# A perceiver layer on one core: cross-attention scores start without the ones of the value blocks, the first value blocks are copied by two engines, and GpSimd's work and its loads change places

## The chip, the cores and the metric

The kernel runs on one core of one Trainium2 chip. The metric is the device time of one execution in microseconds (us), lower is better.

## The reference

Input are 32 sequences of 64 rows with 256 features, and a context of which only the first 64 rows of each sequence can be seen (the cross-attention is causal). Three blocks follow one another, each with a residual:

```python
qp = layernorm(x) @ Wq.T                      # cross-attention, 16 heads of 16
k, v = split(latent_kv @ Wkv_expand.T)
attn = softmax(where(causal, q @ k.T / 4, min))
x = x + (attn @ v) @ Wout.T
x = x + attention(layernorm(x))               # 16 heads of 128, 4 kv heads, cosines on q and k
x = x + bitlinear(value * silu(gate))         # RMS norm, rows rounded to 8 bits, weights to -1, 0, 1
```

## The kernel before, in words

The 2048 rows are 16 tiles of 128 rows (two sequences each) and 4 chunks of 4 tiles. Everything is written by hand for each engine in program order, with semaphores between the engines: TensorE (PE), VectorE (DVE), ScalarE (ACT), GpSimd (POOL) and SyncE (SP), which issues nearly all loads. Phase 1 is the cross-attention, phase 2 the second attention, phase 3 the MLP. The change touches phase 1 alone.

In phase 1 each engine has a function phase_1(c, more) with a loop over the four tiles j of chunk c. For a tile, TensorE writes the scores of 16 heads into PSUM banks 0 and 1 (the causal mask at L1367, then q against a block-diagonal k at L1374), VectorE takes the maximum (L929) and subtracts it into SBUF (L931, semaphore p1_sh), ScalarE takes the exponential (L658), TensorE turns the probabilities (L392, a helper for all transposes), ScalarE copies them out (L645), TensorE multiplies them with the values (attend, L1284), VectorE divides by the sum (L888, L890), TensorE turns and projects (L1306), VectorE adds to the rows (L897). The sum comes from a column of ones that stands beside each head's values in vbd, the "value blocks": vbd is set to zero at L999 and its ones at L1001 and L1002, and the semaphore s_vone reaches 2 with the second of them. TensorE waited for that ahead of all of phase 1 (L1443). The values of a chunk land in PSUM banks 2 and 3 (v_front of TensorE, L1248), and ScalarE copies them into vbd in two pieces of 64 partitions (v_front of ScalarE, L626).

While chunk c is attended, chunk c+1 is prepared in the same loops. At j = 0 VectorE takes the mean and variance of its rows (L850, L856, then L858 and L865, semaphore s_mv). GpSimd raises the variance to the power -0.5 (inv_root, L486, semaphore s_rstd). At j = 1 VectorE waits for that (L944) and normalises the four tiles (L870, semaphore p1_hn), and TensorE makes the keys (k_front, L1237). At j = 2 TensorE turns the normalised rows, ScalarE copies the result as hT_hi (L633), and VectorE makes the rest hT_lo (low_half, L880). At j = 3 TensorE projects q from both (q_front, L1218 to L1220). The keys go to SBUF (kraw, L615), and SyncE spreads them with 16 small transfers into the block-diagonal form (spread_k, L427).

The weights of the second attention come in 20 pieces of 128 x 512 through two staging buffers. SyncE loads piece i (load_piece, L410) when piece i-2 has been used, and GpSimd splits it into a high and a low part (split, L494 and L496). SyncE works off its list in order: the pieces stand between spread_k, the context and the rows of later chunks. GpSimd works in order too: five pieces to a chunk, with the inverse root of a later chunk between them, behind which it waits until VectorE has normalised (wait on p1_hn at L510). The line numbers in the rows are those of the kernel before.

## Time and profile before

| what | us |
|---|---|
| three unprofiled executions | 504.55, 505.5, 512.32 (median 505.5) |
| profiled execution, its own time | 504.04 |
| span of the profiled execution, first to last instruction | 502.2 |
| TensorE busy | 475.7 |
| VectorE busy | 359.4 |
| phase 1, about | 13 to 117 |

The profile is of one execution. Its page gives busy time by engine and a chain of work that ended last. The timeline lists instructions in order of time, with equal ones that follow each other merged, and behind each the idle time of its engine and what ended it. A row of the chain of waits gives a start and how long that piece was the one that all else waited for.

### The profile page before, as it was taken

The page shows a single profiled execution, that of the slowest core. Times are in us where ns is not written, and L with a number is a line of the kernel's source. Part 1 is how long each engine was busy: PE and PEld are TensorE (multiplying, and loading weights), DVE is VectorE, ACT ScalarE, POOL GpSimd, SP SyncE. Part 2 cuts the span into 40 slices and gives each one's busy share as a digit, 9 for nine tenths or more (in the row PEclk, how much of TensorE's full clock was granted, in tenths as well). Part 3 has the DMA queues.
Part 4 walks back from the last instruction along what each step waited for, and adds up shares of the span by engine and source line. Part 5 has one row for each costly group of instructions (what it writes and reads, how often), then busy time and mean ns, then how long its engine had stood idle before and what let it go on. Part 6 is the DMA issues. An engine that isn't in the chain of part 4 may idle for free.

```text
span 502.2 us, 10118 instructions
## 1 busy us (share of the span) xinstructions
PE 475.7 (95%) x4151; PEld 358.9 (71%) x4160; DVE 359.4 (72%) x760; ACT 218.3 (43%) x336; POOL 198.1 (39%) x190
## 2 busy tenths in 40 slices
PE   8799999999879999999999999999999999977796
PEld 4576767777667787778787777778777777654454
DVE  5877787766487985458885655987556876689995
ACT  4666565640643222323232333232333323386796
POOL 4323444250000599999224000140300052237885
PEclk9999999999999999999999999999999999999999
DMA  4724233420240011111000000000000000001011
GB/s 118 210 40 151 53 103 69 139 65 1 75 157 1 8 41 52 50 43 33 1 1 1 2 1 0 1 1 1 0 1 2 1 1 0 1 10 34 28 37 64
DMA packets 21341, 20.08 MB, mean 40 GB/s; under 512 B 9136, under 2 KB 17200, under 8 KB 21296
## 3 DMA queue, kind: packets, MB, share of 16 engines
q1 hardware_dynamic: 20832, 18.98, 13.2%
q8 instruction: 33, 0.54, 0.5%
q10 hardware_dynamic: 464, 0.46, 0.4%
q14 instruction: 12, 0.10, 0.1%
HBM read 15.76 MB, written 2.10 MB: 36 GB/s over the span
## 4 chain that ended last, share of the span: by engine, by line
PE 82%; DVE 8%; issue 3%; ACT 3%; POOL 2%; DMA 1%; ACTq 0%; SPq 0%; POOLq 0%; DVEq 0%
PE psum L1218 16%; PE psum L1220 15%; PE psum L1219 15%; PE psum L392 7%; PE psum L1466 7%; PE psum L1574 7%; PE psum L1306 3%; PE psum L1284 3%; PE psum L1510 3%; PE psum L1374 2%; PE psum L1542 1%; ACT pT_sb L645 1%; DVE hid L1074 1%; DMA xres<-x 1%; PE psum L1367 1%
## 5 line engine op out<-in xcount | busy, mean ns | idle before, releaser
L1135 DVE TENSOR_REDUCE small<-psum 128x8 f32<-128x512 f32 x32 | 22.1, 690 | 66.3 <-PE psum L1574 66.3
L710 ACT CAST oT_hi<-psum 128x512 fp32r<-128x512 f32 x64 | 34.4, 589 | 67.1 <-PE psum L1466 66.9
L486 POOL TENSOR_TENSOR rstd<-veps,power 128x4 f32<-128x4 f32 (+1 forms) x11 | 13.8, 1256 | 115.7 <-DVE mv L865 115.7
L1218 PE MATMUL psum<-oT_hi,wo_hi 128*128 128x512 f32 x128 | 55.6, 434 | 0.0
L813 ACT COPY pT_sb<-psum 128x512 f32<-128x512 f32 x32 | 18.8, 588 | 79.4 <-PE psum L392 79.4
L1218 PE MATMUL psum<-hT_hi,wq_hi 128*128 128x512 f32 x128 | 51.3, 400 | 1.2 <-DVE kT L911 1.1
L917 DVE TENSOR_TENSOR qT_sb<-psum,cosq 128x512 f32<-128x512 f32 x64 | 43.8, 684 | 11.6 <-PE psum L1220 11.3
L1220 PE MATMUL psum<-oT_lo,wo_hi 128*128 128x512 f32 x128 | 50.9, 397 | 0.0
L1219 PE MATMUL psum<-oT_hi,wo_lo 128*128 128x512 f32 x128 | 50.6, 395 | 0.0
L1220 PE MATMUL psum<-hT_lo,wq_hi 128*128 128x512 f32 x128 | 50.1, 392 | 0.0
L1219 PE MATMUL psum<-hT_hi,wq_lo 128*128 128x512 f32 x128 | 50.0, 390 | 0.0
L1015 DVE TENSOR_TENSOR oT_lo<-psum,oT_hi 128x512 fp32r<-128x512 f32 x64 | 43.2, 680 | 5.6 <-ACT oT_hi L710 5.6
L392 PE MATMUL psum<-ident,sc_sb 128*128 128x128 f32 x288 | 39.6, 273 | 2.2 <-DVE sc_sb L1152 1.9
L801 ACT ACTIVATE sc_sb<-sc_sb 128x512 f32<-128x512 f32 x32 | 20.3, 633 | 47.2 <-DVE sc_sb L1137 47.2
L1574 PEld LDWEIGHTS psum<-kT,qT_sb 128*64 128x64 f32 x1024 | 32.4, 138 | 10.9 <-issue 9.8
L392 PEld LDWEIGHTS psum<-ident,sc_sb 128*128 128x128 f32 x288 | 33.6, 140 | 8.1 <-DVE sc_sb L1152 3.3
L1510 PE MATMUL psum<-wgv,uT_sb 128*128 128x512 bf16 x119 | 29.1, 379 | 10.5 <-DVE hid L1074 10.2
L1466 PE MATMUL psum<-pT_sb,v_sb 64*128 64x256 f32 x256 | 36.3, 402 | 1.2 <-ACT v_sb L706 0.8
L1574 PE MATMUL psum<-kT,qT_sb 128*64 128x64 f32 x1024 | 36.9, 225 | 0.6 <-DVE qT_sb L917 0.6
L552 POOL TENSOR_TENSOR sc_sb<-sc_sb,norm_w 128x256 f32<-128x256 f32 x16 | 12.2, 770 | 59.1 <-DVE sc_sb L1051 59.1
L1466 PEld LDWEIGHTS psum<-pT_sb,v_sb 64*128 64x128 f32 x256 | 22.2, 186 | 13.0 <-issue 11.2
L528 POOL TENSOR_SCALAR stage<-stage,winv 128x512 f32<-128x512 f32 x12 | 24.2, 2014 | 16.8 <-DVE winv L1030 16.8
(154 smaller groups left out, 1074.3 us busy)
## 6 DMA issues: line engine op xcount, KB each, us to landing
stage<-a_wq SPq DMA_DIRECT2D x8, 256.0 KB, 3.7
stage<-a_wo SPq DMA_DIRECT2D x8, 256.0 KB, 2.8
wgv<-f_wgvT SPq DMA_DIRECT2D x4, 512.0 KB, 3.9
stage<-f_wgvT SPq DMA_DIRECT2D x8, 256.0 KB, 2.6
out<-xres SPq DMA_DIRECT2D x16, 128.0 KB, 1.7
xres<-x SPq DMA_DIRECT2D x3, 512.0 KB, 5.1
kbd<-kraw SPq DMA_DIRECT2D x48, 32.0 KB, 2.2
wdown<-f_woutT SPq DMA_DIRECT2D x4, 256.0 KB, 4.2
```

Source lines behind the costliest of these rows:

```text
L392: return nc.tensor.matmul(dst, src, idn, start=True, stop=True, is_transpose=True)
L528: nc.gpsimd.tensor_scalar(st, st, winv[:, which:which + 1], 1.0, ALU.mult, ALU.min).then_inc(s_pq, 1)
L710: nc.scalar.copy(o_rows(oT_hi, g, s, e), bank(4 + e).rearrange("p (t h q) -> p t h q", t=2, h=GH)).then_inc(p2_oh, 1)
L917: nc.vector.tensor_tensor(qT2[:, h % 2, :, :], bank(h % 2).rearrange("p (b k) -> p b k", b=CB), per_batch(cosq), ALU.mult).then_inc(p2_qe, 1)
L1015: nc.vector.tensor_tensor(o_rows(oT_lo, g, s, e), bank(4 + e).rearrange("p (t h q) -> p t h q", t=2, h=GH), f32(o_rows(oT_hi, g, s, e)), A ...
L1135: nc.vector.tensor_reduce(small[:, 4, 0:CB], ps, AX.X, ALU.max).then_inc(p2_mx, 1)
L1218: nc.tensor.matmul(dst, w_hi, m_hi, start=k == 0, stop=False)
L1219: nc.tensor.matmul(dst, w_lo, m_hi, start=False, stop=False)
L1220: return nc.tensor.matmul(dst, w_hi, m_lo, start=False, stop=k == nk - 1)
L1466: last = nc.tensor.matmul(psum[:, 4 + e, (t % 2) * 2 * P:(t % 2 + 1) * 2 * P], v_sb[rows, t, g * AD:(g + 1) * AD], pT2[rows, g % 2, t, :], ...
L1510: last = nc.tensor.matmul(bank(b), uT_sb[:, t % SLOTS, k * P:(k + 1) * P], wgv[:, k, c0:c0 + HALF], start=k == 0, stop=k == KD - 1)
L1574: last = nc.tensor.matmul(psum[e * SQ:(e + 1) * SQ, 3, b * SQ:(b + 1) * SQ], qT2[:, e, b, :], kT[:, i // 2, b * SQ:(b + 1) * SQ], start=Tr ...
```

## The change

It does four things.

- TensorE's first scores no longer wait for the ones in vbd. The wait is moved behind the second tile's scores, in front of the keys of chunk 1.
- Of the first chunk's values ScalarE copies only the partitions 0 to 63. VectorE copies the other 64, behind the subtraction of the first tile and ahead of the statistics of chunk 1. TensorE waits for this copy (new semaphore p1_vd) at the same place as for the ones.
- GpSimd takes the inverse root of chunk 1 behind piece 0 and no longer behind piece 1. The inverse roots of chunks 2 and 3 stand at the head of GpSimd's chunks 1 and 2, ahead of pieces 5 and 10, and no longer behind these pieces. The wait for VectorE's normalised rows moves with them.
- SyncE's list holds the pieces two places later against spread_k: none ahead of the first spread_k (before, pieces 2 and 3), pieces 2 to 6 ahead of the second (before, 4 to 8), pieces 7 to 11 ahead of the third (before, 9 to 13).

```diff
--- before.py
+++ after.py
@@ -222,6 +222,7 @@
         p1_ke0 = sem("p1_first_half_k_in_sbuf")
         p1_kbd = [sem(f"p1_block_diagonal_k_ready{i}") for i in range(2)]
         p1_ke = sem("p1_k_in_sbuf")
+        p1_vd = sem("p1_first_values_by_vector")
         p1_ve = sem("p1_v_in_sbuf")
         p1_s = sem("p1_scores_ready")
         p1_mx = sem("p1_max_ready")
@@ -358,6 +359,10 @@
 
             return 2 if d < LATE else 6
 
+        def values_of(e, banks=2):
+            return psum[e * SQ:(e + 1) * SQ, banks:banks + 2, :].rearrange("p c (b g v) -> p (c b) g v",
+                                                                           b=CB // 2, g=OCT)
+
         def k_on_p(w):
             return w.rearrange("(k p) n -> p k n", p=P)
 
@@ -452,7 +457,7 @@
                              x_woutT.rearrange("(m r c) n -> m c r n", r=2, m=KD)[m]).then_inc(s_wout, 16)
             load_x(2)
             for c in range(1, CHUNKS):
-                for i in range(max(2, CHUNK_PIECES * c - 6), CHUNK_PIECES * c - 1):
+                for i in range(max(2, CHUNK_PIECES * c - 8), CHUNK_PIECES * c - 3):
                     load_piece(i)
                 spread_k(c)
                 if c < CHUNKS - 1:
@@ -460,7 +465,7 @@
                 if c == 1:
                     load_x(3)
             load_slices(0)
-            for i in range((CHUNKS - 1) * CHUNK_PIECES - 1, N_ATT):
+            for i in range((CHUNKS - 1) * CHUNK_PIECES - 3, N_ATT):
                 load_piece(i)
             for c in range(1, CHUNKS):
                 load_slices(c)
@@ -501,13 +506,16 @@
                 two = slice(2 * half, 2 * half + 2)
                 nc.gpsimd.tensor_tensor(rstd[:, 0, two], veps[:, 0, two], power[:, 0:2], ALU.pow).then_inc(done, 1)
             for c in range(CHUNKS):
+                if 1 <= c < CHUNKS - 1:
+                    inv_root(0, c + 1, 2 * c + 1)
+                    pool.wait_ge(p1_hn, (c + 2) * CT)
                 for i in range(CHUNK_PIECES):
                     if i == 1 and c + 1 == CHUNKS:
                         pool.wait_ge(p2_hn, CT)
                     split(c * CHUNK_PIECES + i)
-                    if i == (1 if c == 0 else 0) and c + 1 < CHUNKS:
-                        inv_root(0, c + 1, max(2 * c, 1) + 1)
-                        pool.wait_ge(p1_hn, (c + 2) * CT)
+                    if i == 0 and c == 0:
+                        inv_root(0, 1, 2)
+                        pool.wait_ge(p1_hn, 2 * CT)
                     if i == 3 and c == 1:
                         inv_root(1, 0, 4)
 
@@ -623,9 +631,7 @@
                     act.wait_ge(s_vone, 2)
                 for e in range(2):
                     rows = slice(e * SQ, (e + 1) * SQ)
-                    last = nc.scalar.copy(
-                        vbd[rows, :, :, e, 0:XD],
-                        psum[rows, banks:banks + 2, :].rearrange("p c (b g v) -> p (c b) g v", b=CB // 2, g=OCT))
+                    last = nc.scalar.copy(vbd[rows, :, :, e, 0:XD], values_of(e, banks))
                 last.then_inc(p1_ve, 1)
 
             def h_front(c):
@@ -691,7 +697,9 @@
             first_q(0, p1_q0, p1_qe0)
             first_q(1, p1_q, p1_qe)
             k_heads(0, 4, late, range(HQ)).then_inc(p1_ke, 1)
-            v_front(0, banks=2)
+            act.wait_ge(p1_v, 1)
+            act.wait_ge(s_vone, 2)
+            nc.scalar.copy(vbd[0:SQ, :, :, 0, 0:XD], values_of(0)).then_inc(p1_ve, 1)
             phase_1(0, True)
             for it in range(1, CHUNKS - 1):
                 phase_1(it, True)
@@ -930,6 +938,10 @@
                     dve.wait_ge(p1_mx, n + 1)
                     nc.vector.tensor_tensor(s, ps, per_head(small[:, i, :], SQ),
                                             ALU.subtract).then_inc(p1_sh, 1)
+                    if j == 0 and first:
+                        dve.wait_ge(p1_v, 1)
+                        dve.wait_ge(s_vone, 2)
+                        nc.vector.tensor_copy(vbd[SQ:P, :, :, 1, 0:XD], values_of(1)).then_inc(p1_vd, 1)
                     if j == 0 and more:
                         dve.wait_ge(s_x[c + 1], 16)
                         nc.vector.memset(carrier[:, 4 + c:5 + c], 0.0)
@@ -1386,6 +1398,9 @@
                         transpose_probs(c, j - 1)
                     if j == 0 and has(c, -1):
                         v_front(c)
+                    if j == 1 and c == 0:
+                        pe.wait_ge(s_vone, 2)
+                        pe.wait_ge(p1_vd, 1)
                     if j == 1 and more:
                         pe.wait_ge(p1_ve, c + 1)
                         k_front(c + 1)
@@ -1440,7 +1455,6 @@
             first_q(0, p1_lo0, p1_q0)
             first_q(1, p1_lo, p1_q)
             pe.wait_ge(s_set_dve, 3)
-            pe.wait_ge(s_vone, 2)
             phase_1(0, True)
             for it in range(1, CHUNKS - 1):
                 phase_1(it, True)
```

GpSimd in chunks 0 and 1 of phase 1, before. The pair of rows L494 and L496 is one piece (wq and stage are the weights and their staging buffer), row 13 begins piece 1 and row 22 piece 5, and rstd is an inverse root.

```order
13 L494 TENSOR_SCALAR wq_hi<-stage 128x512 [waits piece_loaded1]
14 L496 TENSOR_TENSOR wq_lo<-stage,wq_hi 128x512 [waits pool_split_steps]
15 L486 TENSOR_TENSOR rstd<-veps,power 128x4 [waits row_stats_ready]
16 L494 TENSOR_SCALAR wq_hi<-stage 128x512 [waits piece_loaded0,p1_rows_normalised]
...
20 L494 TENSOR_SCALAR wq_hi<-stage 128x512 [waits piece_loaded0]
21 L496 TENSOR_TENSOR wq_lo<-stage,wq_hi 128x512 [waits pool_split_steps]
22 L494 TENSOR_SCALAR wq_hi<-stage 128x512 [waits piece_loaded1]
23 L496 TENSOR_TENSOR wq_lo<-stage,wq_hi 128x512 [waits pool_split_steps]
24 L486 TENSOR_TENSOR rstd<-veps,power 128x4 [waits row_stats_ready]
25 L494 TENSOR_SCALAR wq_hi<-stage 128x512 [waits piece_loaded0,p1_rows_normalised]
```

GpSimd at the same place with the change. Row 14 begins piece 1, row 20 piece 4, row 23 piece 5.

```order
12 L501 TENSOR_TENSOR wq_lo<-stage,wq_hi 128x512 [waits pool_split_steps]
13 L491 TENSOR_TENSOR rstd<-veps,power 128x4 [waits row_stats_ready]
14 L499 TENSOR_SCALAR wq_hi<-stage 128x512 [waits piece_loaded1,p1_rows_normalised]
15 L501 TENSOR_TENSOR wq_lo<-stage,wq_hi 128x512 [waits pool_split_steps]
...
18 L499 TENSOR_SCALAR wq_hi<-stage 128x512 [waits piece_loaded1]
19 L501 TENSOR_TENSOR wq_lo<-stage,wq_hi 128x512 [waits pool_split_steps]
20 L499 TENSOR_SCALAR wq_hi<-stage 128x512 [waits piece_loaded0]
21 L501 TENSOR_TENSOR wq_lo<-stage,wq_hi 128x512 [waits pool_split_steps]
22 L491 TENSOR_TENSOR rstd<-veps,power 128x4 [waits row_stats_ready]
23 L499 TENSOR_SCALAR wq_hi<-stage 128x512 [waits piece_loaded1,p1_rows_normalised]
```

The inverse root of chunk 1 moved ahead of piece 1, that of chunk 2 from behind piece 5 to behind piece 4. The pieces 1, 2, 3 and 4 now stand between the two; before, it was pieces 2 to 5.

SyncE from the rows of chunk 2 (row 12) to the second spreading of the keys, before. kbd<-kraw is spread_k, ctx_c the context, stage<-a_wq a piece.

```order
12 L400 DMA xres<-x 128x4x256
13 L410 DMA stage<-a_wq 128x512 [waits piece_used] x2
14 L427 DMA kbd<-kraw 16x8x64 [waits second_block_diagonal_k_zero,p1_k_in_sbuf]
15 L427 DMA kbd<-kraw 16x8x64 x15
16 L416 DMA ctx_c<-ctxT 64x512 [waits p1_v_projected]
17 L416 DMA ctx_c<-ctxT 64x512
18 L400 DMA xres<-x 128x4x256
19 L410 DMA stage<-a_wq 128x512 [waits piece_used] x4
20 L410 DMA stage<-a_wk 128x512 [waits piece_used]
21 L427 DMA kbd<-kraw 16x8x64 [waits p1_k_in_sbuf]
```

SyncE at the same place with the change.

```order
12 L405 DMA xres<-x 128x4x256
13 L432 DMA kbd<-kraw 16x8x64 [waits second_block_diagonal_k_zero,p1_k_in_sbuf]
14 L432 DMA kbd<-kraw 16x8x64 x15
15 L421 DMA ctx_c<-ctxT 64x512 [waits p1_v_projected]
16 L421 DMA ctx_c<-ctxT 64x512
17 L405 DMA xres<-x 128x4x256
18 L415 DMA stage<-a_wq 128x512 [waits piece_used] x5
19 L432 DMA kbd<-kraw 16x8x64 [waits p1_k_in_sbuf]
```

Row 13 of before, pieces 2 and 3, is gone from its place. The five pieces behind the rows of chunk 3 (rows 19 and 20 of before, pieces 4 to 8; row 18 now) are pieces 2 to 6.

VectorE from the last ones of vbd to the maximum of the second tile, with the change. Rows 29 and 30 are the first tile's maximum and subtraction.

```order
28 L1014 MEMSET vbd 64x64
29 L937 TENSOR_REDUCE small<-psum 128x16 [waits p1_scores_ready]
30 L939 TENSOR_TENSOR sc_sb<-psum,small 128x1024 [waits p1_max_ready]
31 L944 COPY vbd<-psum 64x64x16 [waits block_diagonal_v_steps,p1_v_projected]
32 L947 MEMSET carrier 128x1 [waits x_loaded1]
33 L858 BN_STATS bn<-xres 128x6 x4
34 L862 MEMSET carrier 128x1 [waits stats_steps]
35 L864 BN_AGGR mv_c<-bn 128x2 x4
36 L866 TENSOR_SCALAR veps<-mv_c 128x4 [waits stats_steps]
37 L873 TENSOR_SCALAR mv<-mv_c 128x8
38 L937 TENSOR_REDUCE small<-psum 128x16 [waits p1_scores_ready]
```

Before, row 31 was not there and the rest stood in the same order, so the copy stands ahead of the statistics and of everything that VectorE does behind them.

## Rows read from the trace of the kernel before

**Rows 1.** The page: busy time, granted TensorE clock, shares of the chain.

```profile
PE 475.7 (95%) x4151; PEld 358.9 (71%) x4160; DVE 359.4 (72%) x760; ACT 218.3 (43%) x336; POOL 198.1 (39%) x190
...
PEclk9999999999999999999999999999999999999999
...
PE 82%; DVE 8%; issue 3%; ACT 3%; POOL 2%; DMA 1%; ACTq 0%; SPq 0%; POOLq 0%; DVEq 0%
```

**Rows 2.** Timeline, head of phase 1: start us, us, engine, line; in brackets idle before.

```profile
13.88 0.28 PE L1220 MATMUL psum<-hT_lo,xwq_hi 128*128 128x256 f32 x1
...
14.70 2.42 ACT L604 ACTIVATE kbd<-psum,own 128x512 f32<-128x512 f32 x4
...
15.23 0.11 DVE L1002 MEMSET vbd<- 64x64 f32 x1
15.44 0.41 PE L1367 MATMUL psum<-causal_bf,ident_bf 64*64 64x512 bf16 x4 [1.27 <-issue]
...
16.78 1.23 DVE L929 TENSOR_REDUCE small<-psum 128x16 f32<-128x1024 f32 x1 [1.44 <-PE psum L1374]
17.65 2.10 ACT L626 COPY vbd<-psum 64x1024 f32<-64x1024 f32 x2 [0.54 <-PE psum L1248]
...
18.04 1.23 DVE L931 TENSOR_TENSOR sc_sb<-psum,small 128x1024 f32<-128x1024 f32 x1
```

**Rows 3.** Timeline of VectorE and GpSimd, statistics of chunk 1.

```profile
20.51 1.27 POOL L496 TENSOR_TENSOR wq_lo<-stage,wq_hi 128x512 fp32r<-128x512 f32 x1
...
21.04 0.77 DVE L858 TENSOR_SCALAR veps<-mv_c 128x4 f32<-128x4 f32 x1
...
21.79 1.21 DVE L929 TENSOR_REDUCE small<-psum 128x16 f32<-128x1024 f32 x1
```

**Rows 4.** Timeline of VectorE, the statistics of chunk 2.

```profile
44.12 0.17 DVE L858 TENSOR_SCALAR veps<-mv_c 128x4 f32<-128x4 f32 x1
```

**Rows 5.** Timeline of GpSimd, pieces 4, 5, 14; inverse roots of chunks 2 and 3.

```profile
44.27 0.62 POOL L494 TENSOR_SCALAR wq_hi<-stage 128x512 fp32r<-128x512 f32 x1 [13.98 <-DMA stage<-a_wq]
...
46.21 0.62 POOL L494 TENSOR_SCALAR wq_hi<-stage 128x512 fp32r<-128x512 f32 x1
...
48.14 1.02 POOL L486 TENSOR_TENSOR rstd<-veps,power 128x4 f32<-128x4 f32 x1
...
73.86 1.02 POOL L486 TENSOR_TENSOR rstd<-veps,power 128x4 f32<-128x4 f32 x1
...
96.14 0.62 POOL L494 TENSOR_SCALAR wo_hi<-stage 128x512 fp32r<-128x512 f32 x1 [12.96 <-DMA stage<-a_wo]
```

**Rows 6.** Timeline of SyncE: issues from the first spread_k on.

```profile
26.28 10.88 SPq L427 DMA_DIRECT2D kbd<-kraw  x16
...
39.12 9.42 SPq L410 DMA_DIRECT2D stage<-a_wq  x4
```

**Rows 7.** DMA view, issues at 39.1 us and at 46.3 us: count, KB, us to landing.

```profile
stage<-a_wq SPq DMA_DIRECT2D x1, 256.0 KB, 5.1
...
stage<-a_wq SPq DMA_DIRECT2D x1, 256.0 KB, 2.6
```

**Rows 8.** Timeline of VectorE: normalised rows and low half of chunk 2, chunk 3.

```profile
49.44 1.38 DVE L870 TENSOR_SCALAR hn<-xres,mv,rstd 128x256 f32<-128x256 f32 x4
...
55.23 1.23 DVE L880 TENSOR_TENSOR hT_lo<-psum,hT_hi 128x1024 fp32r<-128x1024 f32 x1
...
74.92 1.38 DVE L870 TENSOR_SCALAR hn<-xres,mv,rstd 128x256 f32<-128x256 f32 x4 [0.44 <-POOL rstd L486]
...
93.30 1.38 DVE L870 TENSOR_SCALAR hn<-xres,mv,rstd 128x256 f32<-128x256 f32 x4
```

**Rows 9.** Chain that ended last: start us, us, what.

```profile
24.41 0.41 PE psum L1367 x4
...
57.24 0.24 PE psum L1218
```

**Rows 10.** Timeline of TensorE: attend of the second tile of chunk 1.

```profile
52.61 1.13 PE L1284 MATMUL psum<-vbd,pT_sb 128*64 128x34 f32 x32 [0.23 <-ACT pT_sb L645]
```

## The prediction

> **What bounds the kernel now.** I read the page first: TensorE is busy for 475.7 of 502.2 us, its granted clock is full in every slice, and 82% of the chain that ended last is TensorE [rows 1]. So a stop of another engine counts only where TensorE then stands still, and all that the change touches lies in the first 117 us. What is saved or lost there is carried to the end, as TensorE has hardly a gap behind it that could take it up. Then I read the timeline of the head. TensorE issues its last q matmul at 13.88 and its first scores at 15.44, 0.1 us after VectorE's last ones in the value blocks (15.23 + 0.11) [rows 2]. That wait is the one which is taken away. Next, the timeline of VectorE around the statistics of chunk 1, where VectorE works without a pause [rows 2, 3]: there, not TensorE, sets the pace until the chain returns to TensorE at 24.41 [rows 9]. Last, GpSimd and SyncE at chunk 1, since inverse roots and loads change places [rows 5 to 7].
>
> **The start of the scores.** The scores follow the last q matmul at once, at about 14.05 (13.88 and a part of its 0.28) [rows 2]. Before, the maximum began 16.78 - 15.44 = 1.34 us behind the first of them, now at 15.39, just behind VectorE's own last ones, which end at 15.34. That is 1.39 us earlier. If TensorE needed all of the 0.28 it is 1.28, and more than 1.4 cannot be, since VectorE is not free before.
>
> **The copy on VectorE.** It stands behind the first subtraction and ahead of the statistics, so all of it is on VectorE's path. No row shows it. ScalarE takes 2.10 / 2 = 1.05 us for the same half, VectorE 1.23 us for an instruction of the same 1024 columns from PSUM, and at the least the half of that, 0.6, if half the partitions were half the work [rows 2]. I take 1.15, near to VectorE's own row less the overlap with the next instruction. ScalarE is relieved of 1.05 us, but its exponential of the first tile is not what is late: the maximum of the second tile waits for VectorE, whatever ScalarE does. The wait of TensorE for this copy stands in front of the keys of chunk 1. The copy ends near 19.0 and TensorE comes there near 20.4, so it costs nothing; if it were later, the keys and the first attend would stand behind it.
>
> **The inverse root behind piece 0.** The addition of the small constant to the variance took 0.77 us at 21.04, and 0.17 us in chunk 2 [rows 3, 4]. It ended at 21.81, as GpSimd's second instruction of piece 1 did (20.51 + 1.27 = 21.78) [rows 3]. With piece 1 behind the inverse root GpSimd is idle there, and 0.60 us go. By the Trainium skill (SBUF — State Buffer, Who interferes with whom) VectorE and GpSimd have one pair of ports in common, which the one that starts first holds for a whole instruction, and a tensor_scalar in a two-port mode wants it. By that rule the 0.60 us go as I reckon; without it they could stay. The trace agrees in the end times above.
>
> Together the maximum of the second tile comes 1.39 - 1.15 + 0.60 = 0.84 us earlier than 21.79, and so does everything that follows to the end of chunk 0. The bounds are 1.28 - 1.23 = 0.05 (copy at its longest, none of the 0.60 back) and 1.4 - 0.6 + 0.6 = 1.4.
>
> **Chunk 1: the inverse root becomes late.** The first spread_k is issued from 26.28 - 0.84 on and takes SyncE 10.88 us [rows 6]. Behind it and behind the context and the rows of chunk 3 came pieces 4 and 5 at 39.12; now it is pieces 2 and 3, at 38.28. With the 5.1 us to landing of that row [rows 7] GpSimd begins piece 2 at 44.27 - 0.84 = 43.43. A piece takes 46.21 - 44.27 = 1.94 us [rows 5]. Before, pieces 4 and 5 were both loaded and the inverse root of chunk 2 came behind them, at 48.14. Now it has piece 4 ahead of it, and the load of piece 4 waits until piece 2 has left its buffer, at 45.37. Such a lone load took 2.6 us to landing [rows 7], with 0.1 for the two handovers that is 48.1. Piece 4 is split at 50.05, the inverse root takes 1.02 us [rows 5], and VectorE can normalise at 51.1, where it did at 49.44 [rows 8]. VectorE itself would come there at 48.6, so it stands still for 2.5 us, with the maximum of the third tile queued behind it and TensorE's turn of the normalised rows waiting for it.
>
> What does that cost on TensorE? The attend that follows (52.61) [rows 10] moves by some 0.3 us only. The later point is the projection of q: hT_lo ended at 55.23 + 1.23 = 56.46 [rows 8], and TensorE took up the projection at 57.24 [rows 9], so 0.78 us of cover. The chain normalise, turn, hT_hi, hT_lo has no other slack, as ScalarE's exponential ahead of hT_hi hangs on the same VectorE. It moves by 51.1 - 49.44 = 1.66 us, and TensorE by 1.66 - 0.78 = 0.88 us against before. The 0.84 us of the head are contained in that: they are gone, and 0.9 us are lost.
>
> **Chunks 2 and 3.** The second spread_k no longer stands behind piece 8 and begins about 2.8 us earlier, so the pieces behind it come earlier too. I get the end of the inverse root of chunk 3 at 75.0 (it was 73.86 + 1.02 = 74.88) [rows 5]. VectorE waited 0.44 us for it and began at 74.92 [rows 8]. It now comes at 74.48 + 0.9 = 75.4, and finds it ready. In chunk 3 the pieces 12 and 13 land near 92.6, where piece 14 began at 96.14 [rows 5], so they run beside the normalising at 93.30 + 0.9 [rows 8]. If VectorE is held there as at 21.04, it is for at most one instruction of GpSimd, 1.27 us [rows 3], less the cover of 0.78 found in chunk 1: 0.5 us; the other end is 0. I take 0, as most of such an instruction will be over when VectorE arrives. The last pieces end by about 113 us, far from their use in the second attention.
>
> **The sum.** On the profiled execution's 504.04 us: + 0.9 us, 504.9. The unprofiled runs have 504.55 at the lowest and 505.5 as median, so I put the base between, at 504.9, and say 505.8 us. All cases lie within 2% (10 us), which is about what a measurement of this kernel can tell from no change.
>
> **Rivals.**
> - The inverse root is not what is late, because piece 4 comes soon enough or TensorE has more cover than 0.78. For it: TensorE has work of its own in that stretch, and the attend is hardly moved. Against: with L for the landing the sum is L - 1.7, so the loss vanishes only below 1.7 us, and the row says 2.6. Time: 504.9 - 0.84 = 504.1.
> - Slower: the load of piece 4 takes 5.1 us, as the one at 39.12 did [rows 7], by other transfers beside it. Every 0.1 us beyond 2.6 is then lost in full, 2.5 us more: 508.3. Against: the rows of chunk 3 have landed when piece 4 is issued, and no spread_k runs.
> - The head gives less: the 0.77 us was not GpSimd's doing. Everything, the loads too, is then only 0.24 us earlier, and the loss in chunk 1 is 0.6 us larger: 506.4.
> - The change does not do what it says, as the scores wait for something else from 14.05 on. The keys of the early half and the first q are in SBUF before 13.4, and the mask is ready, so I see nothing. It would cost the whole 1.39 us: 507.2.
>
> **Chances.** The forecast 0.62, the hidden inverse root 0.15, the long load 0.08, the smaller head 0.12, the last 0.03. The range is 504.0 to 508.3: below it takes in the hidden inverse root, above the long load. No mechanism gives 10 us: faster 0.01, within 0.97, slower 0.02.
>
> **What would show it.** In the changed kernel's timeline: the first scores near 14.05; a VectorE copy of 64 x 1024 near 17.8 for 1.15 us; the addition to the variance in chunk 1 at 0.17 us; the second tile's maximum near 20.95; GpSimd waiting for a load ahead of piece 4 near 47.3; the inverse root of chunk 2 ending near 51.05 with VectorE waiting some 2.5 us for it; the projection of q in chunk 1 near 58.1. If VectorE does not wait there, or the projection begins before 57.24, the forecast is wrong.

## The result, and the profile after

The changed kernel takes 509.8 us, the median of 20 executions (506.66 to 515.12); the kernel before has 507.69 in 20 executions of the same comparison (503.79 to 512.32). The ratio is 1.0054, with an interval of 1.0028 to 1.0081: some 2.7 us slower (1.4 to 4.1), within 2% and yet measured. The forecast was 505.8 us (504.0 to 508.3). It had the sign right and the size wrong (+0.9 us forecast), and it stood on a base 2.8 us too low: the three executions of before that were shown have 505.5 as median and the forecast took 504.9, all twenty have 507.69. The profiled execution of the changed kernel took 513.52 us.

The page of the changed kernel: busy times, granted clock, shares of the chain.

```profile
PE 483.3 (94%) x4160; PEld 362.6 (71%) x4160; DVE 362.2 (71%) x761; ACT 217.1 (42%) x335; POOL 197.9 (39%) x190
...
PEclk9999799999999999999999999999999999998899
...
PE 77%; DVE 10%; ACT 3%; issue 3%; SPq 2%; DMA 2%; POOL 2%; ACTq 0%; POOLq 0%; DVEq 0%
```

Two things are new against [rows 1]. TensorE's share of the chain fell from 82 to 77%. SyncE's queue (SPq) has 2% of it and had none, the DMAs' part rose from 1 to 2%, VectorE's from 8 to 10%: a wait has come up that was not there. And TensorE is 7.6 us longer busy with the same work; its granted clock falls in the fifth slice (51 to 64 us) and in two near the end.

Timeline of the changed kernel, head of phase 1 (start us, us, then as before).

```profile
13.99 0.41 PE L1379 MATMUL psum<-causal_bf,ident_bf 64*64 64x512 bf16 x4
...
15.35 1.22 DVE L937 TENSOR_REDUCE small<-psum 128x16 f32<-128x1024 f32 x1 [0.17 <-PE psum L1386]
16.61 1.22 DVE L939 TENSOR_TENSOR sc_sb<-psum,small 128x1024 f32<-128x1024 f32 x1
17.86 1.23 DVE L944 COPY vbd<-psum 64x1024 f32<-64x1024 f32 x1
19.13 0.42 DVE L858 BATCH_NORM_STATS2 bn<-xres 128x6 f32<-128x256 f32 x1
...
20.98 0.17 DVE L866 TENSOR_SCALAR veps<-mv_c 128x4 f32<-128x4 f32 x1
21.25 1.22 DVE L937 TENSOR_REDUCE small<-psum 128x16 f32<-128x1024 f32 x1
```

The head did what was forecast. The scores begin at 13.99, no longer 15.44 [rows 2]; the copy takes 1.23 us and 1.27 of VectorE's time with what lies around it (17.86 to 19.13); the addition takes 0.17, no longer 0.77 [rows 3]. The second tile's maximum comes at 21.25 and was at 21.79: 0.54 us gained, of 0.84. The same stretch of VectorE in the kernel before has the statistics at:

```profile
19.18 0.42 DVE L850 BATCH_NORM_STATS2 bn<-xres 128x6 f32<-128x256 f32 x1
```

From the start of the subtraction to the first of the statistics it was 19.18 - 18.04 = 1.14 us and is now 19.13 - 16.61 = 2.52, so the copy adds 1.38. From the addition to the maximum it was 21.79 - 21.04 = 0.75 us and is now 0.27, so the short addition gives 0.48. With the 1.43 of the start (16.78 - 15.35) that is 1.43 - 1.38 + 0.48 = 0.53.

Timeline of SyncE, then of GpSimd, VectorE and TensorE in chunk 1.

```profile
25.74 11.43 SPq L432 DMA_DIRECT2D kbd<-kraw  x16
...
39.13 12.97 SPq L415 DMA_DIRECT2D stage<-a_wq  x5
...
44.51 0.62 POOL L499 TENSOR_SCALAR wq_hi<-stage 128x512 fp32r<-128x512 f32 x1 [16.80 <-DMA stage<-a_wq]
...
49.78 0.62 POOL L499 TENSOR_SCALAR wq_hi<-stage 128x512 fp32r<-128x512 f32 x1 [1.36 <-DMA stage<-a_wq]
50.48 1.27 POOL L501 TENSOR_TENSOR wq_lo<-stage,wq_hi 128x512 fp32r<-128x512 f32 x1
51.71 1.01 POOL L491 TENSOR_TENSOR rstd<-veps,power 128x4 f32<-128x4 f32 x1
...
52.76 1.38 DVE L878 TENSOR_SCALAR hn<-xres,mv,rstd 128x256 f32<-128x256 f32 x4 [3.77 <-POOL rstd L491]
...
53.32 1.94 PE L397 MATMUL psum<-ident,hn 128*128 128x128 f32 x8 [2.35 <-DVE hn L878]
55.19 1.93 PE L1296 MATMUL psum<-vbd,pT_sb 128*64 128x34 f32 x32
```

Read from below. TensorE stands, that is, has nothing to do, for 2.35 us until the normalised rows come; VectorE has stood for 3.77 for the inverse root; GpSimd came to it behind piece 4, and waited 1.36 us for the load of that piece. The rows are normalised 3.32 us later than in [rows 8], 1.66 us later than forecast. Two terms made that: SyncE gave out its first piece at 39.13, as before [rows 6], although chunk 1 began 0.5 us earlier (its 16 small transfers took 11.43 us to issue, not 10.88; why is open), and the load of piece 4 took 3.2 us to landing, not 2.6.

The last two rows of the timeline show more. The eight turns take 1.94 us and the attend 1.93, where the attend took 1.13 [rows 10]. The granted clock of that stretch (start:end us, its length, busy us and instructions of PE, PEld, DVE, ACT, POOL, then the clock, the share of the DMAs and GB/s):

```profile
50.00:55.00 5.00, 2.65 (x17) 2.30 (x15) 2.24 (x5) 1.38 (x2) 3.33 (x5) 0.80 0.31 92
55.00:60.00 5.00, 5.00 (x50) 3.58 (x52) 3.02 (x6) 1.96 (x2) 3.05 (x3) 0.52 0.36 50
60.00:65.00 5.00, 5.00 (x50) 3.71 (x42) 3.16 (x3) 2.67 (x4) 0.00 (x0) 1.00 0.34 61
```

In finer steps:

```profile
52.50:53.00 0.50, 0.00 (x0) 0.00 (x0) 0.24 (x1) 0.00 (x0) 0.22 (x1) 1.00 0.33 119
53.00:53.50 0.50, 0.18 (x1) 0.21 (x2) 0.50 (x3) 0.00 (x0) 0.00 (x0) 0.50 0.91 341
...
60.00:60.50 0.50, 0.50 (x16) 0.15 (x8) 0.50 (x1) 0.00 (x0) 0.00 (x0) 1.00 0.42 52
```

The clock falls to half, its level of 1.2 GHz, at 53.0, in the last part of the stand, and is back at 2.4 GHz 6.8 us later (59.50 to 60.00 has 0.67). The kernel before has full clock there [rows 1].

Chunk 3, GpSimd and VectorE, changed kernel.

```profile
96.94 0.62 POOL L499 TENSOR_SCALAR wo_hi<-stage 128x512 fp32r<-128x512 f32 x1 [12.07 <-DMA stage<-a_wo]
97.64 1.28 POOL L501 TENSOR_TENSOR wo_lo<-stage,wo_hi 128x512 fp32r<-128x512 f32 x1
98.32 3.05 DVE L878 TENSOR_SCALAR hn<-xres,mv,rstd 128x256 f32<-128x256 f32 x4
98.87 0.67 POOL L499 TENSOR_SCALAR wo_hi<-stage 128x512 fp32r<-128x512 f32 x1
99.63 1.27 POOL L501 TENSOR_TENSOR wo_lo<-stage,wo_hi 128x512 fp32r<-128x512 f32 x1
```

The four normalisings of the second attention's first rows take 3.05 us beside pieces 12 and 13. They took 1.38 [rows 8], when piece 14 came only behind them [rows 5]. The tile's own view has them one by one (least, median and most ns of one):

```profile
L878 DVE TENSOR_SCALAR hn<-xres,mv,rstd x4: 402/724/1437, 98.3 to 101.0; 128x256 f32<-128x256 f32 x4
```

One was undisturbed at 402, the longest took 1437, and the two between have a mean of 724. The first of the second attention's scores stands at 123.65, before at 117.29: 6.36 of the 9.48 us between the two profiled executions are lost in phase 1. The other 3 us lie in the MLP, at the lower clock of two of the last slices.

One execution is thus no measure of the change. The experiments use two measures. The first is the length of each chunk in the trace, from the first maximum of a chunk to that of the next. The second is the ratio of the times to those of before. The new kernels were timed in 12 executions each, e8 and e11 in 6.

### The profile page after: what moved, and what is told of

Read it like the earlier page. It is cut to its first block, busy times and chain, and to the rows that moved or that the text cites. A ratio compares the mean times of both kernels' runs of the same rounds, so it can differ in the third digit from the quotient of the medians.

```text
span 511.7 us, 10128 instructions
## 1 busy us (share of the span) xinstructions
PE 483.3 (94%) x4160; PEld 362.6 (71%) x4160; DVE 362.2 (71%) x761; ACT 217.1 (42%) x335; POOL 197.9 (39%) x190
## 4 chain that ended last, share of the span: by engine, by line
PE 77%; DVE 10%; ACT 3%; issue 3%; SPq 2%; DMA 2%; POOL 2%; ACTq 0%; POOLq 0%; DVEq 0%
PE psum L1230 16%; PE psum L1232 15%; PE psum L1231 14%; PE psum L1480 7%; PE psum L1588 7%; PE psum L397 6%; PE psum L1524 4%; PE psum L1318 2%; SPq L432 2%; PE psum L1296 2%; PE psum L1556 2%; DMA stage<-a_wq 2%; PE psum L394 1%; DVE hid L1086 1%; PE psum L1386 1%
## 5 line engine op out<-in xcount | busy, mean ns | idle before, releaser
L1524 PE MATMUL psum<-wgv,uT_sb 128*128 128x512 bf16 x128 | 32.2, 394 | 9.2 <-DVE hid L1086 9.2
```

What stands on the lines that cost most here:

```text
L1524: last = nc.tensor.matmul(bank(b), uT_sb[:, t % SLOTS, k * P:(k + 1) * P], wgv[:, k, c0:c0 + HALF], start=k == 0, stop=k == KD - 1)
```

## The experiments

| kernel | second maximum | first max of chunk 1 | chunk 1 | chunk 2 | chunk 3, to its last max | median us | ratio to before, interval |
|---|---|---|---|---|---|---|---|
| before | 21.79 | 38.87 | 25.69 | 23.91 | 17.40 | 505.7 to 507.7 | 1 |
| after | 21.25 | 38.34 | 31.31 | 23.84 | 18.70 | 509.8 | 1.0054 [1.0028, 1.0081] |
| e0 | 21.59 | 38.68 | 27.36 | 23.85 | 18.75 | 512.95 | 1.0085 [1.0042, 1.0127] |
| e1 | 21.49 | 38.58 | 25.69 | 23.85 | 17.41 | 507.89 | 1.0004 [0.9968, 1.0039] |
| e2 | 21.40 | 38.49 | 27.33 | 23.85 | 19.40 | 510.36 | 1.0050 [1.0013, 1.0086] |
| e4 | 22.84 | 39.93 | 25.68 | 24.45 | 17.41 | 509.57 | 1.0046 [1.0009, 1.0083] |
| e3 | 21.74 | 40.33 | 27.30 | 23.85 | 17.43 | 508.21 | 1.0027 [0.9988, 1.0065] |
| e5 | 21.39 | 38.79 | 27.15 | 23.85 | 18.37 | 509.59 | 1.0063 [1.0021, 1.0105] |
| e7 | 20.57 | 37.94 | 26.21 | 24.50 | 17.41 | 508.21 | 0.9999 [0.9959, 1.0039] |
| e8 | 22.74 | 39.84 | 33.96 | 23.86 | 19.28 | 513.74 | 1.0148 [1.0089, 1.0206] |
| e6 | 21.06 | 38.18 | 25.69 | 24.07 | 17.41 | 505.20 | 0.9989 [0.9948, 1.0029] |
| e9 | 19.83 | 42.19 | 25.68 | 24.04 | 17.41 | 507.04 | 1.0021 [0.9985, 1.0056] |
| e10 | 19.87 | 38.32 | 25.95 | 24.59 | 17.41 | 508.50 | 1.0033 [0.9993, 1.0073] |
| e11 | 22.12 | 39.22 | 30.25 | 23.85 | 18.38 | 515.55 | 1.0186 [1.0132, 1.0241] |

**e0: the changed kernel once more.** No edit; a second profile of it.

> The changed kernel once more, beside the others of this call. Both theories: 2 to 3 us slower than the kernel before. Theory A (late inverse root, then a fallen TensorE clock) expects VectorE to normalise chunk 2 at 51 to 53 us again and TensorE to stand still for over 1.5 us in chunk 1; the granted clock falls there in executions in which the stand is over 2 us. Theory B (the order of GpSimd and the loads is harmless, the measured loss is noise of TensorE's clock in phase 3) expects that the loss goes when only executions with a full clock are compared.

```profile
48.41 0.62 POOL L499 TENSOR_SCALAR wq_hi<-stage 128x512 fp32r<-128x512 f32 x1 [0.68 <-DMA stage<-a_wq]
...
51.39 1.38 DVE L878 TENSOR_SCALAR hn<-xres,mv,rstd 128x256 f32<-128x256 f32 x4 [2.06 <-POOL rstd L491]
...
51.95 1.31 PE L397 MATMUL psum<-ident,hn 128*128 128x128 f32 x8 [0.63 <-DVE hn L878]
53.19 1.13 PE L1296 MATMUL psum<-vbd,pT_sb 128*64 128x34 f32 x32
```

That is the timeline of the same kernel in another execution. Piece 4 landed 2.5 us after its issue, VectorE stood 2.06 us, TensorE only 0.63, and the attend took its usual 1.13. So the loss in chunk 1 is 27.36 - 25.69 = 1.67 us here and 31.31 - 25.69 = 5.62 in the profile after. Against before, the parts of e0 are -0.19 up to chunk 1, +1.67 in chunk 1, -0.06 in chunk 2 and +1.35 in chunk 3: +2.77 together. Its second attention starts 2.82 us late (120.11 against 117.29), and 2.7 is what the comparison of the two kernels measured. What this doesn't account for is why chunk 1 costs 4 us more in one execution than in the other.

The rival, that the loss is only TensorE's clock in the MLP, is out: the six of the changed kernel's 20 executions with a mean granted clock of 0.999 took 506.66 to 508.04 us, and the kernel before at that clock took 503.78 to 505.15.

**e1: the loads where they were.** SyncE's list of before, all else changed.

```diff
-                for i in range(max(2, CHUNK_PIECES * c - 8), CHUNK_PIECES * c - 3):
+                for i in range(max(2, CHUNK_PIECES * c - 6), CHUNK_PIECES * c - 1):
...
-            for i in range((CHUNKS - 1) * CHUNK_PIECES - 3, N_ATT):
+            for i in range((CHUNKS - 1) * CHUNK_PIECES - 1, N_ATT):
```

> The changed kernel with SyncE's list of pieces as it was before, so that pieces 2 and 3 come ahead of the first spread_k. Theory A: piece 4 is loaded long before GpSimd comes to it, the inverse root of chunk 2 ends near 48.5 us, VectorE does not wait over 0.5 us for it, TensorE has no stand in chunk 1, and pieces 12 and 13 do not run beside the normalising in chunk 3. Time 0.3 to 1 us under the kernel before, 3 us under the changed kernel. Theory B: no difference from the changed kernel.

Timeline of VectorE, chunks 1 and 3:

```profile
49.15 1.38 DVE L878 TENSOR_SCALAR hn<-xres,mv,rstd 128x256 f32<-128x256 f32 x4
...
92.95 1.37 DVE L878 TENSOR_SCALAR hn<-xres,mv,rstd 128x256 f32<-128x256 f32 x4
```

No wait at either place: chunk 1 takes 25.69 and chunk 3 17.41, as before, and the second attention starts at 116.95, 0.34 us ahead of before. With the rest as changed, both losses hang on SyncE's two numbers alone.

**e2: the stand filled.** Nine matmuls whose result nobody reads, in TensorE's wait for the normalised rows of chunk 1.

```diff
+                        if c == 1:
+                            for _ in range(9):
+                                nc.tensor.matmul(bank(2), ident_bf[:, :], causal_bf[:, :], start=True, stop=True)
```

> The changed kernel with 9 matmuls of 128 x 512 whose result nobody reads, in TensorE's stand ahead of the turn of chunk 2's rows; the stand itself stays. Theory A, if the fallen clock is a part of its own: the granted clock stays at 1.0 through 50 to 65 us, the scores of the fourth tile begin near 56.5 instead of 59.05, and the time is 1.5 to 2.5 us under a profile with a fallen clock, while VectorE's wait for the inverse root stays at 3 to 4 us. If the clock costs nothing: the same time as the changed kernel.

Chunk 1 took 27.33, the same as e0's 27.36, and VectorE waited 1.94 us, not 3 to 4. This run tells nothing of the clock: e0 shows that the execution without the filler can keep its full clock too. The question is asked again with a longer stand in e11.

**e4: the head alone.** TensorE's wait and VectorE's copy as changed; GpSimd's order and SyncE's list as before.

```diff
-                if 1 <= c < CHUNKS - 1:
-                    inv_root(0, c + 1, 2 * c + 1)
-                    pool.wait_ge(p1_hn, (c + 2) * CT)
...
+                    if i == (1 if c == 0 else 0) and c + 1 < CHUNKS:
+                        inv_root(0, c + 1, max(2 * c, 1) + 1)
+                        pool.wait_ge(p1_hn, (c + 2) * CT)
```

and e1's two lines.

> The first two parts of the change alone (scores do not wait for the ones, VectorE copies half of the first values); GpSimd's order and SyncE's list as before. Theory A: the second tile's maximum begins 1.4 us earlier less 1.25 us for the copy, so 0.1 us earlier than before, with the addition to the variance still at 0.77 us if GpSimd's piece 1 lies beside it; no stand in chunk 1; time within 0.3 us of the kernel before. Theory B, that the copy on VectorE or the early scores are what costs: 2 us slower than before.

Timeline of GpSimd and VectorE:

```profile
21.45 1.27 POOL L501 TENSOR_TENSOR wq_lo<-stage,wq_hi 128x512 fp32r<-128x512 f32 x1
...
21.50 1.24 DVE L863 TENSOR_SCALAR veps<-mv_c 128x4 f32<-128x4 f32 x1
```

The addition began 0.05 us behind GpSimd's instruction and ended at 22.74, with it (22.72). It lasts for the whole of it. The second maximum comes at 22.84, a microsecond later than before and not 0.1 us earlier as expected. Chunk 2 takes 24.45 and not 23.91, as VectorE waits 0.98 us for the inverse root of chunk 3, and the second attention starts at 118.89, 1.60 us late. The kernel is slower (1.0046), though only by some 0.3 us when both are read off at the same mean clock (how is told under "The base"). The head's edit is thus worth something only with the inverse root in its new place, and what the addition costs depends on when GpSimd begins piece 0, which was at 17.6 to 20.7 us in these profiles. The same head and order in e8 and e11 have the second maximum at 22.74 and 22.12.

**e3: the chunk 3 pieces behind the rows.** GpSimd waits ahead of piece 12, no longer ahead of piece 16, until the first rows of the second attention are normalised (semaphore p2_hn), which is in chunk 3.

```diff
-                    if i == 1 and c + 1 == CHUNKS:
+                    if i == 2 and c + 2 == CHUNKS:
                         pool.wait_ge(p2_hn, CT)
```

> The changed kernel with GpSimd's wait for the normalised rows of the second attention moved ahead of piece 12 (it stood ahead of piece 16), so that no piece runs beside the normalising in chunk 3. Theory A2 (two losses: the late root in chunk 1, and VectorE held by GpSimd in chunk 3): the four normalisings of chunk 3 take 1.4 us again instead of 3.0 to 3.8, and the end of phase 1 comes about 1.5 us earlier than in the changed kernel, while the late root in chunk 1 stays as it is (VectorE waits 2 us or more). Theory A1 (only chunk 1 costs, chunk 3 is covered): the four take 1.4 us, but the end of phase 1 does not move.

Timeline of VectorE and GpSimd:

```profile
96.31 1.38 DVE L878 TENSOR_SCALAR hn<-xres,mv,rstd 128x256 f32<-128x256 f32 x4
...
97.77 0.62 POOL L499 TENSOR_SCALAR wo_hi<-stage 128x512 fp32r<-128x512 f32 x1 [14.91 <-DVE hn L878]
```

The normalising takes 1.38 again and chunk 3 17.43. With the same loads and the same number of pieces, only their meeting with VectorE is gone, and with it all of the 1.3 us: the loss in chunk 3 is that meeting. At the same mean clock of 0.999 e3 has 505.9 us, 1.1 us under the changed kernel. Chunk 1 keeps its loss (27.30). Chunk 0 is 1.5 us longer in this profile from the second maximum to chunk 1 (18.59, before 17.08), with a granted clock of 0.66 from 25 to 30 us.

e3's TensorE and granted clock in chunk 0 and in the MLP:

```profile
24.37 0.41 PE L1379 MATMUL psum<-causal_bf,ident_bf 64*64 64x512 bf16 x4 [1.47 <-DVE sc_sb L939]
25.00:25.50 0.50, 0.50 (x12) 0.22 (x4) 0.50 (x3) 0.50 (x2) 0.00 (x0) 0.60 0.00 0
...
466.69 1.89 PE L1524 MATMUL psum<-wgv,uT_sb 128*128 128x512 bf16 x8 [3.21 <-DVE hid L1086]
460.00:465.00 5.00, 3.42 (x28) 1.87 (x25) 2.70 (x7) 4.58 (x7) 2.56 (x4) 1.00 0.08 28
465.00:470.00 5.00, 3.31 (x26) 2.10 (x27) 4.84 (x11) 2.07 (x4) 3.84 (x6) 1.00 0.08 26
```

Here the clock fell behind a stand of 1.47 us, which after and e0 have at the same place and kept their clock, and it did not fall behind one of 3.21 us.

**e5: order and loads alone.** GpSimd and SyncE as changed, the head as before (TensorE waits for the ones ahead of phase 1, ScalarE copies both halves).

```diff
-            nc.scalar.copy(vbd[0:SQ, :, :, 0, 0:XD], values_of(0)).then_inc(p1_ve, 1)
+            v_front(0, banks=2)
...
-                        nc.vector.tensor_copy(vbd[SQ:P, :, :, 1, 0:XD], values_of(1)).then_inc(p1_vd, 1)
...
-                    if j == 1 and c == 0:
-                        pe.wait_ge(s_vone, 2)
-                        pe.wait_ge(p1_vd, 1)
...
+            pe.wait_ge(s_vone, 2)
```

> The kernel before with only GpSimd's new order and SyncE's new list; scores and values as before. Theory A2: the second maximum 0.6 us earlier (no piece beside the addition to the variance), then both losses in full: VectorE waits about 2 us for the root of chunk 2, the normalising of chunk 3 takes about 3 us, and phase 1 ends 2.5 to 3 us later than before. If the head were a part of the loss, it would end no later than before.

VectorE waits 1.85 us for the inverse root in chunk 1, and chunk 3's normalising takes 2.72. The losses are 1.46 and 0.97, near those with the head changed (e0: 1.67 and 1.35). The inverse root behind piece 0 alone brought the second maximum from 21.79 to 21.39, so e5 has 0.4 of the 0.54 us that the whole head gains.

**e7: ScalarE copies both halves.** e1, and VectorE's copy is taken back.

```diff
-            nc.scalar.copy(vbd[0:SQ, :, :, 0, 0:XD], values_of(0)).then_inc(p1_ve, 1)
+            v_front(0, banks=2)
...
-                        nc.vector.tensor_copy(vbd[SQ:P, :, :, 1, 0:XD], values_of(1)).then_inc(p1_vd, 1)
```

> The changed kernel with SyncE's list as before and with ScalarE copying both halves of the first values, none of it on VectorE. If the copy's 1.25 us on VectorE are in full on the path, the second maximum begins near 20.2 instead of 21.4, and phase 1 ends 1.2 us earlier than with the loads as before alone: 1.5 to 1.8 us under the kernel before. If ScalarE is then what is late (its exponential of the first tile begins 1.2 us later), it gains less than 0.5 us.

The second maximum comes at 20.57, 0.92 us earlier than e1's, although the addition is held in this run (0.86). But chunk 1 now takes 26.21: VectorE comes earlier to an inverse root that stands behind loads, and waits 0.91 us for it. And chunk 2 takes 24.50, since its first scores stand. Timeline of TensorE:

```profile
62.72 0.41 PE L1373 MATMUL psum<-causal_bf,ident_bf 64*64 64x512 bf16 x4 [0.96 <-issue]
```

The profile names no releaser there, but the scores of a chunk need the first eight of the 16 transfers that spread its keys. The eighth was issued at 60.48 and took 2.2 us to landing, so it landed at 62.7, when the scores began. No run parts the two, yet the times fit. The second attention starts at 117.48, 0.19 us later than before, where 1.5 to 1.8 us less were expected; the ratio of 0.9999 is hardly better than e1's 1.0004.

**e8: late loads, old roots.** The changed list of SyncE and the changed head with GpSimd's old order (e4's diff without e1's lines).

> The changed kernel with GpSimd's order as before and SyncE's new list, so that the inverse root of chunk 2 stands behind piece 5. Theory A: a whole piece more is ahead of it, the root of chunk 2 ends near 53, VectorE waits 3.5 to 4 us, TensorE stands still for more than 2.5 us there, and in the profile its granted clock falls behind that stand. Time 2 us or more over the changed kernel. If the new list is harmless by itself: the time of the head alone.

Timeline of TensorE, and the granted clock of e8:

```profile
51.43 1.04 PE L397 MATMUL psum<-ident,sc_sb 128*128 128x128 f32 x8
57.27 1.94 PE L397 MATMUL psum<-ident,hn 128*128 128x128 f32 x8 [4.80 <-DVE hn L875]
```

```profile
50.00:55.00 5.00, 2.47 (x31) 1.62 (x30) 0.42 (x1) 1.43 (x3) 3.03 (x4) 0.98 0.20 66
55.00:60.00 5.00, 2.73 (x24) 2.43 (x26) 3.26 (x6) 0.00 (x0) 3.41 (x4) 0.50 0.43 88
60.00:65.00 5.00, 5.00 (x44) 3.03 (x42) 2.72 (x5) 1.96 (x2) 0.15 (x1) 0.50 0.38 52
```

With the inverse root behind piece 5, and late loads, VectorE waits 6.23 us for it and TensorE stands for 4.80 us. The clock falls late in that stand, at 54.8, and stays at half for 10.2 us. The kernel is 1.5% slower. So GpSimd's new order is what the late loads need: it softens their price. With the loads as before it earns a little in chunk 2, which takes 23.85 in e1 and 24.45 in e4.

**e11: the long stand filled.** e8 with 20 matmuls whose result nobody reads, at the place of e2's.

> The run with the loads late and the old roots (TensorE's stand 4.8 us, granted clock 0.5 behind it, chunk 1 34.0 us from maximum to maximum) with 20 matmuls in the stand whose result nobody reads. Theory A: VectorE still waits about 6 us, but the granted clock stays at 1.0, and chunk 1 takes 3 to 4.5 us less, near 30. If the fallen clock cost nothing, it takes 34 again.

```profile
51.69 4.48 PE L1408 MATMUL psum<-causal_bf,ident_bf 128*128 128x512 bf16 x20
56.00 1.04 PE L397 MATMUL psum<-ident,hn 128*128 128x128 f32 x8
56.97 1.13 PE L1293 MATMUL psum<-vbd,pT_sb 128*64 128x34 f32 x32
```

```profile
50.00:55.00 5.00, 5.00 (x38) 2.83 (x31) 0.63 (x2) 1.38 (x2) 4.14 (x5) 1.00 0.40 111
55.00:60.00 5.00, 5.00 (x70) 3.55 (x68) 4.21 (x8) 1.82 (x2) 1.89 (x2) 1.00 0.39 55
```

Those are the timeline and the clock of e11. A load landed sooner, so VectorE waits 4.51 us and not 6.23. The rows are normalised from 54.37 on, and in the profile after the turn began 0.56 us behind that, so the stand would have been one of some 3.2 us (51.69 to 54.93). The filler fills it and lasts about 1.1 us beyond it. The clock stays at 1.00 there, and the turns and the attend have their usual lengths. From the normalising to the first maximum of chunk 2 it takes 15.10 us, as in before (15.12), e0 (14.65) and e2 (14.74). In the two with the fallen clock it is 16.89 (after) and 17.09 (e8). So the fall costs some 2 us.

The late rows alone do not bring it on, since e0 and e11 have them and kept their clock. The falls in after, e3, e8 and e9 each came in or behind a stand of TensorE, which points to its standing still, but a stand is not enough: e3 shows one of 3.21 us without a fall. In phase 2 before, e0, e1, e6, e7, e10 and e11 all have a stand of 1.14 us at the same place (it ends at 150.18 in before, at 149.62 in e6). The clock fell to 0.50 behind it in e6 (at 150.7), e7, e10 and e11, and stayed at 1.00 in before, e0 and e1. So e11 is one profile in which the clock might have held without the filler too; that the filler kept it is not shown.

By its time the filler brings no gain: e11 is at 1.0186 [1.0132, 1.0241] and e8 at 1.0148 [1.0089, 1.0206]. Chunk 1 is 3.71 us shorter in e11's profile, of which 1.7 are a load that landed sooner, yet its six timed executions are no faster. The reason for that stays open; the 1.1 us by which the filler lasts too long may be a part of it.

**e6: the scores alone.** Before, with only TensorE's wait moved.

```diff
+                    if j == 1 and c == 0:
+                        pe.wait_ge(s_vone, 2)
...
-            pe.wait_ge(s_vone, 2)
             phase_1(0, True)
```

> The kernel before with one edit: TensorE's wait for the ones stands behind the second tile's scores. ScalarE copies both halves, GpSimd and SyncE as before. The first maximum 1.4 us earlier. The addition to the variance comes 1.3 us earlier, into GpSimd's second instruction of a piece, and is held up to 1.3 us: I expect 0.7 to 1.3 us for it, and the second maximum 0.8 to 1.4 us earlier than 21.8. Whether it reaches the end of phase 1 hangs on the root of chunk 2: if loads and pieces set it, 0.5 us or less of it is left when the second attention begins.

The second maximum comes at 21.06, 0.73 us earlier than before, a little less than expected; of the start's gain a part goes into the addition, which is held for 1.10 us. At the second attention 0.51 us are left (116.78).

**e9: roots ahead, no loads moved.** e7's head and list; GpSimd takes the inverse roots of chunks 2 and 3 one piece earlier still, ahead of pieces 4 and 9.

```diff
-                if 1 <= c < CHUNKS - 1:
-                    inv_root(0, c + 1, 2 * c + 1)
-                    pool.wait_ge(p1_hn, (c + 2) * CT)
...
+                    if i == 0 and 1 <= c < CHUNKS - 1:
+                        pool.wait_ge(p1_hn, (c + 2) * CT)
+                    if i == CHUNK_PIECES - 1 and c < CHUNKS - 2:
+                        inv_root(0, c + 2, 2 * c + 3)
```

> As the run with ScalarE copying both halves (loads as before), and the roots of chunks 2 and 3 stand ahead of pieces 4 and 9. If in that run the root behind piece 4 took the head's gain back, VectorE now waits for no root in chunks 1 and 2, chunk 1 takes 25.7 us from maximum to maximum instead of 26.2, and the second attention begins 1.2 to 1.8 us earlier than in the kernel before (117.29): the first kernel of this case that is faster than before, by some 0.3%. If other things held it, it begins no earlier than with ScalarE's copy alone.

No chunk waits for a root, and the second maximum is 1.96 us earlier than before. In its profile the gain is lost at once, since the clock falls in chunk 0:

```profile
20.00:25.00 5.00, 4.81 (x30) 2.98 (x30) 2.27 (x2) 2.89 (x4) 1.01 (x1) 0.50 0.27 88
```

The fall began at 19.5, in a stand of 0.96 us that followed one of 1.74. Chunk 1 begins at 42.19, 3.3 us late, and the second attention at 120.74, where 1.2 to 1.8 us less than 117.29 were expected. With 1.0021 [0.9985, 1.0056] the kernel isn't told apart from before.

**e10: also ahead of piece 0.** e9 with piece 0 behind the inverse root of chunk 1.

```diff
-                    split(c * CHUNK_PIECES + i)
                     if i == 0 and c == 0:
                         inv_root(0, 1, 2)
                         pool.wait_ge(p1_hn, 2 * CT)
+                    split(c * CHUNK_PIECES + i)
```

> As the run before it, and the root of chunk 1 stands ahead of piece 0 too, so that GpSimd does nothing beside the addition to the variance. The addition takes 0.17 us, the second maximum is 0.3 to 0.6 us earlier still; pieces 0 and 1 are split later, so the first spread_k starts near 28.5. If its keys are then late for chunk 1, TensorE waits there and the gain is gone.

No piece can run beside the addition now (0.17), and the second maximum is as early as e9's and not 0.3 to 0.6 us earlier still; the clock is kept in phase 1. But chunk 1 begins at 38.32, 0.55 us ahead of before and no longer 1.9, the normalising of chunk 2 meets piece 4 (1.94 us for it, not 1.38), the scores of chunk 2 stand for 1.21 us as e7's do for 0.96, and the second attention starts at 117.69, 0.40 us later than before: 1.0033 [0.9993, 1.0073]. In these profiles phase 1 takes up a gain of the head almost wholly at the later meetings with loads and keys.

## Why the prediction was wrong, point by point

The forecast was 4.0 us too low, 505.8 for 509.8. Of that 2.8 us lie in the base. The rest (1.2 us by the medians, 1.8 by the ratio) is the change itself, +0.9 us forecast against the measured ratio's +2.7. By e0's profile, +2.77 in phase 1, what is missing are the 1.35 us of chunk 3, put at 0, and 0.6 us in and ahead of chunk 1 (1.48 for 0.88).

- **What bounds the kernel.** Right. What was lost in phase 1 reached the end: at the same mean clock of 0.999, e2's second attention starts 3.21 us later than before's (120.50 for 117.29) and its execution takes 3.09 us longer (507.13 for 504.04).
- **The start of the scores, the copy, the held addition.** Right in mechanism: 13.99 for "about 14.05", and 0.17 for the addition. The step "0.84 us earlier" was mis-sized: 0.54 in the profile after, since the copy added 1.38 us to VectorE's path for the 1.15 put down, and the shorter addition gave 0.48 for 0.60. It was 0.20 to 0.39 in e0, e1 and e2, as the whole head shifts by some tenths from one execution to the next. The rule of the Trainium skill (SBUF — State Buffer, Who interferes with whom), by which GpSimd and VectorE hold their common ports for a whole instruction, agrees: e4's addition ended with GpSimd's instruction.
- **The inverse root becomes late in chunk 1.** Right in mechanism, and e1 shows it: without the late loads the wait is gone. The step "38.28 ... 43.43" failed: the gain of the head did not reach the loads (39.13 and 43.80 or 44.51), as the first spread_k began at 25.74 or 26.09 for 25.44 and SyncE's 16 issues took 0.2 to 0.55 us longer. The landing of piece 4 was 2.5 to 3.2 us for 2.6. The "0.78 us of cover" was too much: in e0 the normalised rows came 2.14 us later in the chunk (51.39 - 38.68 against 49.44 - 38.87), TensorE lost 1.67, so 0.47 are covered. Within the chunk 0.88 + 0.84 = 1.72 were forecast and 1.67 came in e0, since a smaller delay met a smaller cover. Against before it is 0.88 forecast and 1.67 - 0.19 = 1.48 measured, and what is missing there is the gain of the head.
- **Chunks 2 and 3.** That VectorE "finds it ready" in chunk 2 was right (no wait, 23.85). "I take 0" for chunk 3 is the step of the sum for the change that failed: 1.35 us in e0. The overlap was seen, but it was reckoned as one held instruction, at most 1.27 less cover, 0.5. In fact the VectorE instructions and GpSimd's met more than once: 2.7 to 3.8 us for 1.38. The chunk lost 0.97 to 2.0, and e3, which parts the two, gives it back. By the rule of the Trainium skill (SBUF — State Buffer, Who interferes with whom) each instruction can be held for a whole one of the other engine; the lengths of 402 to 1437 ns in one run of four agree.
- **The clock.** No step had it. In the profile after TensorE was granted half its clock from the end of a stand of 2.35 us on, and the chunk cost some 2 us more. The price of a wait was taken to be its length. The measured loss does not need this: 6.8 us at half clock lower the mean of an execution by 0.5 x 6.8 / 511.7 = 0.007, and 7 of the 20 executions have 0.996 or 0.999, so it did not happen in them. The rival of the long load came near in form (a later piece 4), but priced it at its length alone.
- **The base.** This was the largest error in the number. The lowest of before's executions and their median of three put it at 504.9; 20 executions give 507.69. An execution's time follows the mean granted clock that is listed with it, about 4.4 us for 0.01, and three say little of that. Read off a straight line of time over clock at 0.999, before has 504.5 to 504.8 and the changed kernel 507.0 to 507.1, which is some +2.4 us.

What stays open: in how many of the other 13 executions the clock falls in chunk 1 (it did in one of two profiles), what besides a stand makes it fall, and why e11's full clock there did not show in its time. Of the kernels without the late loads (e1, e4, e6, e7, e9, e10), e6 and e9 lie 1 us below before at equal clock, but no comparison parts them from it.

## What to carry to other kernels

When a list of loads is moved back so that another stage gets its transfers sooner, follow each queue past that point for the rest of the phase: two places in SyncE's list made one inverse root late, and put two pieces beside VectorE's work 50 us on. An overlap of GpSimd with a run of VectorE instructions is to be priced over the run, not as one of them. And a wait that makes TensorE stand costs its own length and, in some executions, what the granted clock takes behind it: a stand of 2.35 us cost some 2 us beyond itself in one profile, and one of 3.21 us nothing in another. Last, a forecast of tenths of a microsecond needs a base from many executions: three of them put it 2.8 us too low.

## What the runs showed of the hardware that was not expected

- The granted clock fell to 0.50 in or behind stands of TensorE of 1.14, 1.47, 2.35 and 4.80 us in single profiles, for 3.4 to 10.2 us. It did not fall behind one of 3.21 us (e3), nor behind those of 1.14 and 1.47 us at the same places of other profiles, nor in e11, where matmuls filled a stand of some 3.2 us. In chunk 1 a fall cost some 2 us.
- Four normalisings of 0.40 us each (1.38 us together) beside GpSimd's pieces took 2.7 to 3.8 us in all.
- A 256 KB load took 2.5 to 5.3 us to landing, in the same place 2.5 in one execution and 3.2 in another.
